# A graph layer and a mixture of experts on one core: who makes the weighted one-hots of the gathered tiles

## The edit

`first_hot` of the first chunk becomes `early_hot` of chunk `s`, and ScalarE calls it in the first five chunks; VectorE makes one-hots in the last chunk alone. The Relu goes over all tiles of a block in one instruction. The two scratch tiles hold three tiles instead of two.

```diff
--- before.py
+++ after.py
@@ -175,8 +175,8 @@
         odd = place("odd", parts["xnT"][1], 2 * D).bitcast(i32).rearrange("p (t d) -> p t d", t=2)
         over = place("over", parts["odd"][1], 4 * D).rearrange("p (i t d) -> p i t d", i=2, t=2)
         eps = sb("eps", [P, 1], f32)
-        apart = sb("apart", [P, POP[0], P], f32)
-        alike = sb("alike", [P, POP[0], P], f32)
+        apart = sb("apart", [P, max(POP[:-1]), P], f32)
+        alike = sb("alike", [P, max(POP[:-1]), P], f32)
         eps_root = sb("eps_root", [P, 1], f32)
         shift = sb("shift", [P, NB, 1], f32)
         stats = sb("stats", [P, UN, 6], f32)
@@ -267,7 +267,7 @@
             "total_ready base_ready var_ready std_ready ln_ready xn_ready tp_ready xt_ready hp_ready h_evac h_stored "
 
             "run_ready rec_ready calm row_ready xr_ready tail_ready rank_ready sort_used sort_done table_ready "
-            "idx_ready hot_ready first_hot_ready agg_done acc_added "
+            "idx_ready hot_ready early_hot_ready agg_done acc_added "
 
             "x2_ready tp2_ready xt2_ready lg_ready lmax_ready exp_ready hote_ready pos_ready place_ready "
             "seat_done seats_ready from_ready row_from_ready x1_out "
@@ -605,25 +605,24 @@
                         act.activation(xr[:, u, :], xT[:, bass.ds(g * UN + u, 1), :], ACT.Copy
                                        ).then_inc(S["xr_ready"], 1)
 
-            def first_hot(g, us):
+            def early_hot(s, g, us):
                 for u in us:
-                    at = TAB[0] + g * (UN * POP[0]) + u * POP[0]
-                    for j in range(POP[0]):
+                    at = TAB[s] + g * (UN * POP[s]) + u * POP[s]
+                    for j in range(POP[s]):
                         act.activation(apart[:, j, :], iota_node[:, :], ACT.Abs,
                                        bias=t_src[:, bass.ds(at + j, 1)], scale=-1.0)
                     act.drain()
-                    for j in range(POP[0]):
-                        act.activation(alike[:, j, :], apart[:, j, :], ACT.Relu, bias=1.0, scale=-1.0)
+                    act.activation(alike[:, 0:POP[s], :], apart[:, 0:POP[s], :], ACT.Relu, bias=1.0, scale=-1.0)
                     act.drain()
-                    for j in range(POP[0]):
+                    for j in range(POP[s]):
                         last = act.activation(hot[:, u * NJ + j, :], alike[:, j, :], ACT.Copy,
                                               scale=t_w[:, bass.ds(at + j, 1)])
-                    last.then_inc(S["first_hot_ready"], 1)
-
-            def index_and_hot(g):
+                    last.then_inc(S["early_hot_ready"], 1)
+
+            def index_and_hot(s, g):
                 for u in range(UN):
-                    index_group(0, g, (u,))
-                    first_hot(g, (u,))
+                    index_group(s, g, (u,))
+                    early_hot(s, g, (u,))
 
             def keep_carried(s):
 
@@ -643,17 +642,13 @@
                 index_group(s, 0, range(0, 2))
                 if s == 0:
                     act.wait_ge(S["h_stored"], NG * 16)
-                    first_hot(0, range(0, 2))
+                early_hot(s, 0, range(0, 2))
                 keep_carried(s)
                 next_records(s + 1)
                 index_group(s, 0, range(2, UN))
-                if s == 0:
-                    first_hot(0, range(2, UN))
+                early_hot(s, 0, range(2, UN))
                 with act.Fori(1, NG) as g:
-                    if s == 0:
-                        index_and_hot(g)
-                    else:
-                        index_group(s, g)
+                    index_and_hot(s, g)
 
             def more(s, k):
                 act.wait_ge(R["table_ready"], k + 1)
@@ -854,7 +849,7 @@
                                          rhs=at_blk[:, c, :], start=False, stop=False)
                 last.then_inc(S["sort_used"], 1)
 
-            def aggregate(Q, n, u, tiles, fetched_tiles, own=None, first=False):
+            def aggregate(Q, n, u, tiles, fetched_tiles, own=None, early=False):
                 pe.wait_ge(Q["acc_added"], n * UN + used(AG, u))
                 if own is not None:
 
@@ -865,10 +860,10 @@
                     pe.matmul(b(AG[u])[:, 0:D], lhsT=ones_row[:, :], rhs=bias_sum[:, :],
                               start=False, stop=False)
                 pe.wait_ge(Q["fetch"][u], fetched_tiles * 16)
-                if first:
-                    pe.wait_ge(S["first_hot_ready"], n * UN + (u + 1))
+                if early:
+                    pe.wait_ge(S["early_hot_ready"], n * UN + (u + 1))
                 else:
-                    pe.wait_ge(Q["hot_ready"], n * UN + (u + 1) - (NB if Q is S else 0))
+                    pe.wait_ge(Q["hot_ready"], n * UN + (u + 1) - ((SC - 1) * NB if Q is S else 0))
                 for j in range(tiles):
                     last = pe.matmul(b(AG[u])[:, 0:D], lhsT=hot[:, u * NJ + j, :],
                                      rhs=fetched[:, u * NJ + j, :],
@@ -881,7 +876,7 @@
                     tiles = TAIL[s] if last and u == UN - 1 else POP[s]
                     ahead = (NG * sum(POP[:s]) if u < UN - 1 else (NG - 1) * sum(POP[:s]) + sum(TAIL[:s]))
                     aggregate(S, g + s * NG, u, tiles, g * POP[s] + (ahead + tiles),
-                              own=g + ((s - 1) * NG + 1) if u == s - 1 else None, first=(s == 0))
+                              own=g + ((s - 1) * NG + 1) if u == s - 1 else None, early=(s < SC - 1))
 
             for t in range(NB + 1):
                 if t < NB:
@@ -1326,10 +1321,8 @@
 
                 g, u = t // UN, t % UN
                 add_block(S, g + s * NG, g, u)
-                if g == NG - 1:
+                if g == NG - 1 and s == SC - 2:
                     hot_block(s + 1, 0, u)
-                elif s > 0:
-                    hot_block(s, g + 1, u)
 
             for s in range(SC - 1):
                 for t in range(NB):
```

## The program it belongs to

```python
def _L0_gnn_ref(x, edge_row, edge_col, edge_val, weight_l, bias_l, weight_r, bias_r):
    h = x @ weight_l
    msgs = edge_val[:, None] * h[edge_col]
    agg = jax.ops.segment_sum(msgs, edge_row, num_segments=N)
    out = agg + bias_l
    out = out + x @ weight_r + bias_r
    return out
...
x = x + _L0_gnn_ref(_layernorm(x, axis=-1), src, dst, edge_weight, ...)
x = x + _L0_ffn_ref(_layernorm(x, axis=-1)[None], ...)[0]
```

## Baseline

| | |
|---|---|
| time before, median of 3 runs | 866.35 us (866.28 to 868.58) |
| the profiled execution: its own time, its span | 865.63 us, 863.9 us |
| TensorE (PE) busy | 689.7 us, 80% |
| VectorE (DVE) busy | 653.7 us, 76% |
| GpSimd (POOL) busy | 520.8 us, 60% |
| ScalarE (ACT) busy | 284.2 us, 33% |
| 440 gathers on GpSimd (L466): busy, idle ahead of them | 421.7 us, 191.3 us |

### Profiler output for the unedited kernel

How to read it: one execution, slowest core, us unless ns; L and a number is a source line. 1 busy time by engine, 2 the same in 40 slices (tenths; PEclk the granted TensorE clock), 3 DMA queues, 4 the chain that set the end, 5 groups by cost and what they waited for, 6 DMA issues and landing times.

```text
span 863.9 us, 14279 instructions
## 1 busy us (share of the span) xinstructions
PE 689.7 (80%) x4538; PEld 560.4 (65%) x4538; DVE 653.7 (76%) x1796; ACT 284.2 (33%) x706; POOL 520.8 (60%) x541
## 2 busy tenths in 40 slices
PE   4895885898769876887678856787783999999995
PEld 3683664576547654766456635676672999999995
DVE  5885999798999998988798855566554676666762
ACT  5569742000100010000000001232241677776661
POOL 6007755777777777777777777777714044444433
PEclk9796798699989998999899987878875999999998
DMA  7122322333333333333333345555523344445510
GB/s 226 63 70 89 104 84 80 104 105 104 106 106 105 105 104 104 106 105 106 102 108 105 104 130 177 166 166 163 166 91 109 125 108 117 113 130 136 142 22 9
DMA packets 52144, 96.41 MB, mean 112 GB/s; under 512 B 10404, under 2 KB 34932, under 8 KB 52084
## 3 DMA queue, kind: packets, MB, share of 16 engines
q0 software_dynamic: 27136, 64.67, 27.3%
q1 hardware_dynamic: 24660, 30.71, 10.8%
q10 hardware_dynamic: 288, 0.26, 0.1%
HBM read 83.06 MB, written 13.76 MB: 112 GB/s over the span
## 4 chain that ended last, share of the span: by engine, by line
PE 50%; DVE 35%; issue 7%; DVEq 3%; DMA 2%; ACT 1%; POOL 1%; ACTq 0%; POOLq 0%
PE bank L873 14%; DVE late L1170 9%; PE bank L1013 7%; PE bank L1014 7%; PE bank L1015 7%; DVE late L305 6%; DVE early L1194 6%; PE ps_sort L853 5%; DVE nodes L1204 3%; PE bank L863 2%; DVE steps L1099 2%; DVE rank L1140 2%; PE bank L865 1%; PE bank L808 1%; DMA landed<-h_rows,idx 1%
## 5 line engine op out<-in xcount | busy, mean ns | idle before, releaser
L466 POOL DMA_INDIRECT landed<-h_rows,idx x440 | 421.7, 959 | 191.3 <-issue 120.4
L873 PE MATMUL bank<-landed,early 128*128 128x256 f32 x880 | 253.2, 435 | 76.3 <-issue 46.9
L873 PEld LDWEIGHTS bank<-landed,early 128*128 128x128 f32 x880 | 178.3, 214 | 126.1 <-issue 70.5
L598 ACT ACTIVATE idx<-t_dst 128x3 uint32 (+4 forms) x150 | 30.2, 203 | 422.6 <-PE bank L873 422.5
L853 PE MATMUL ps_sort<-late 125*128 125x150 bf16 x1650 | 132.0, 231 | 30.7 <-DVE late L1170 29.7
L853 PEld LDWEIGHTS ps_sort<-late 125*128 125x128 bf16 x1650 | 107.8, 98 | 62.6 <-DVE late L1170 55.2
L1170 DVE TENSOR_SCALAR late<-iota_rank,rank 125x512 bf16<-125x512 f16 (+1 forms) x425 | 129.3, 363 | 0.0
L1204 DVE TENSOR_TENSOR nodes<-nodes,bank 128x256 f32<-128x256 f32 x150 | 61.8, 412 | 85.5 <-PE bank L873 84.7
L1194 DVE TENSOR_SCALAR early<-iota_node,t_src,t_w 128x128 f32<-128x128 f32 x400 | 115.7, 358 | 0.0
L490 POOL DMA_INDIRECT landed<-norm_rows,row_from x32 | 33.9, 1059 | 111.0 <-ACT row_from L723 60.9
L1536 DVE TENSOR_TENSOR hid<-early,hid 128x490 fp32r<-128x490 f32 x64 | 42.6, 666 | 48.4 <-ACT early L744 48.3
(11 more groups left out here) (203 smaller groups left out, 1090.6 us busy)
## 6 DMA issues: line engine op xcount, KB each, us to landing
late<-in_L_ffn_w_dram SPq DMA_DIRECT2D x16, 1024.0 KB, 5.3
landed<-h_rows,idx POOLq DMA_INDIRECT x440
h_rows<-early SPq DMA_DIRECT2D x5, 640.0 KB, 3.4
norm_rows<-early SPq DMA_DIRECT2D x5, 640.0 KB, 3.8
nodes<-in_x_dram SPq DMA_DIRECT2D x4, 640.0 KB, 7.3
out_dram<-nodes SPq DMA_DIRECT2D x4, 640.0 KB
nodes<-in_x_dram SPq DMA_DIRECT2D x1, 512.0 KB
out_dram<-nodes SPq DMA_DIRECT2D x1, 512.0 KB
```

The lines of the kernel that those rows point to most:

```text
L466: pool.indirect_dma_start(fetched[:, u * NJ + j, :], None, h_rows, bass.IndirectOffsetOnAxis(ap=idx[:, u, j:j + 1], axis=0)).then_inc(Q["f ...
L873: last = pe.matmul(b(AG[u])[:, 0:D], lhsT=hot[:, u * NJ + j, :], rhs=fetched[:, u * NJ + j, :], start=(j == 0 and own is None), stop=(j == ...
```

## Expected

GpSimd's back-to-back gathers were taken as the bound; 0 to 0.6 us lost after the first chunk against 1 to 2 us gained from less stretched gathers summed to -1 us, giving 865.4 us, 8 in 10 between 862.6 and 868.4.

## Measured

About level: a run takes 0.37% less time than it did.

The kernel after takes 861.64 us (median of 20 runs, 858.72 to 864.24), the kernel before 865.36 us over 20 runs (860.76 to 868.58); the three runs known ahead of the prediction gave 866.35 us. The ratio is 0.9963, with a 95% interval of 0.9954 to 0.9973: faster by 0.37%.

What follows compares the result with a forecast made beforehand.

Steps and rivals of the forecast that it cites:

- within 0.3%: Whole kernel: the predicted time lies within 0.3% of the time before; chance 0.61, against 0.20 faster and 0.19 slower.
- GpSimd is the bound: Over 200 to 520 us: GpSimd issues gathers back to back, one per 1.25 us, never waiting over 0.3 us for an index.
- the one-hots' own time on VectorE, put at 108 us: Chunks two to five: 300 one-hots at about 0.36 us leave VectorE, 27 us a chunk, none on GpSimd's path.
- ScalarE keeps up: Per block of three tiles: ScalarE needs about 3.1 us, GpSimd 3.75 us.
- a loss of up to 0.6 us at the second chunk's start: After the first chunk: third block's indices come after about 5.8 plus 1.2 us, against 7.5 us of gathers; 0 to 0.6 us lost.
- The strongest way to be slower: Four chunk starts: VectorE and TensorE stay as far behind, each start waits some 2 us for third block's indices; 874 us.
- 1 to 2 us from gathers that are less often stretched: Gathers on GpSimd: a gain of 1 to 2 us, as they average 0.955 us against 0.94 at best.
- The starting point: Whole kernel: the time before was taken as 866.35 us, from three runs, and 1 us was taken off it.

## Afterwards

### Why the prediction was wrong

I forecast 865.4 us, 862.6 to 868.4, "within 0.3%" the likeliest; 861.64 us was measured, faster by 0.37%, below the range. The mechanism was named, but as a small term.

**The main cause.** GpSimd sets the pace: from the second chunk's start to the last gather, its gathers follow each other with 0.3 us between them, before and after (in the first chunk's last groups and at the second's start seven of them wait 0.7 to 3.0 us in either kernel). Some of the gathers take longer to issue than their usual 0.945 us, and the records of the traces show which: those that start while VectorE runs one of certain instructions on SBUF, one-hots among them. Of the 49 gathers of 970 ns or more in chunks two to five of the kernel before, 35 end 0.81 to 0.82 us after the end of the VectorE instruction that was running 0.13 us after their start. With 300 one-hots gone from VectorE the stretch of all gathers shrank from 565.14 to 562.10 us and the gathers' busy time in it from 421.74 to 418.60 us, the idle time between those of chunks two to five staying at 89.26 us to the hundredth. With these one-hots left out of the kernel before and made by nobody, the kernel took 861.43 us against 864.00, a ratio of 0.9967, and the same gather times as the kernel after. So what pays is VectorE's relief, through GpSimd; that ScalarE does the work instead costs nothing that the runs show.

**Right: GpSimd is the bound, and the one-hots' own time on VectorE, put at 108 us, is on no path.** 74 us less VectorE work gave 3 us in the gathers' stretch. VectorE turned it into waiting for TensorE (102.8 us from 200 to 520 us, 34.3 before).

**Right: ScalarE keeps up.** I estimated 3.1 us a block; a block took 2.83 us against GpSimd's 3.75.

**Not borne out: a loss of up to 0.6 us at the second chunk's start.** None came; the first gather there waits 3.02 us in both kernels, and no later one waits more than the usual 0.3 us. The strongest way to be slower, some 2 us at four starts for the indices of the third block, did not occur either. With ScalarE making the one-hots and VectorE kept as full as before by one-hots or products that nobody reads, GpSimd did wait 1.0 and 2.3 us more between the gathers of chunks two to five (4.5 us with wider products). At the two long waits with the products as short as the old one-hots, ScalarE had itself stood idle, 3.02 and 0.95 us, until TensorE was through with the slot: it was not behind with its one-hots.

**The step that failed: "1 to 2 us from gathers that are less often stretched".** The mechanism was right and this term of the sum too small: the stretch of all gathers shrank by 3.04 us, 2.37 us of it over chunks two to five, where the one-hots had been. I had put down to the one-hots only a share of the 15 ns by which the mean gather of my window (0.955 us) lies above the shortest (0.94). Over the 293 gathers of these chunks the mean fell by 8 ns (957 to 949 ns).

What I left out of the sum is that the gathers then also meet VectorE's other instructions less often at the wrong moment. Sorted by what VectorE ran 0.13 us after a gather's start, 1.33 of the 2.37 us come from gathers that had met a one-hot; the rest comes almost wholly from gathers that had met three other steps of the sort: the product of two f32 operands in SBUF (0.39), its 16-bit rank rows (0.13), and a bf16 product with rank rows behind it (0.51). With the one-hots replaced in the kernel before by products from PSUM that kept VectorE full, the 59 gathers that met such a product took no longer than usual (0.01 us in all), while those that met the rest of VectorE's work took 2.4 us more than usual, about as before the change (2.2). So the gathers gave back half (279.39 us, between 280.53 and 277.97), and the time was 1.0003 of that before, with an interval of 0.9987 to 1.0019, which cannot tell a half from nothing. These sums are of one profile each, and what the rest of VectorE's work costs hangs on how the two engines fall together: with such products beside ScalarE's one-hots it was 3.4 us, and the gathers took 280.53 us, as long as before the change. Why they fall better with the one-hots gone, beyond VectorE's having more room, stays open.

**The starting point.** I took 1 us off the 866.35 us of three runs. Over 20 runs the kernel before takes 865.36 us, so 1 us of the 3.8 us by which I was off lay there; from 865.36 the same sum would have given 864.4.

The Trainium skill, SBUF — State Buffer, in the section Who interferes with whom, states that VectorE and GpSimd share a pair of SBUF ports, that a `tensor_scalar` can run in a mode that holds the pair, and that a DMA issued by GpSimd then waits with its descriptors; ScalarE has ports of its own. This trace agrees: gathers grow with VectorE's one-hots (280.53 us) and not with ScalarE's (278.16), and 35 of the 49 long ones end 0.81 to 0.82 us after a VectorE instruction does. The same skill, VectorE: DVE Perf Modes, Why PSUM operands drop a tier, states that an operand in PSUM keeps an instruction out of that mode; of the gathers that had a product from PSUM running 0.13 us after their start none took over 0.96 us (59 gathers), while 20 of the 61 that had a one-hot from SBUF there took 970 ns or more and ended 0.81 to 0.82 us after it.

### What to carry to other kernels

Where GpSimd issues transfers back to back and sets the pace, look at the mean of one issue against the shortest: the difference times the count bounds what shorter issues can give, here 14 ns (0.959 less 0.945 us) times 440, some 6 us, of which half was to be had. Then look at what VectorE was running when the long ones began: nearly all of the 3.65 us that the gathers of chunks two to five took above the usual length lay under four kinds of VectorE instruction. Take VectorE work off such a stretch even though VectorE is off the path, and give it to an engine that has time; the gain is bounded by that difference, not by the work moved (6 us here, not 74). Where one engine's instructions hold up another's, count all that the freed engine does at other moments afterwards, not only the instructions that were removed.

### What the runs showed of the hardware

A `tensor_tensor` can stretch a gather too, and by more than a one-hot (in the kernel before no gather that met a one-hot in chunks two to five took over 1.07 us). In the timeline of the kernel before:

```profile
152.02 0.55 DVE L1123 TENSOR_TENSOR steps<-steps 125x375 f32<-125x375 f32 x1
152.16 1.23 POOL L466 DMA_INDIRECT landed<-h_rows,idx  x1 [0.30 <-issue]
...
422.11 0.55 DVE L1123 TENSOR_TENSOR steps<-steps 125x375 f32<-125x375 f32 x1
422.16 1.31 POOL L466 DMA_INDIRECT landed<-h_rows,idx  x1 [0.30 <-issue]
```

Both gathers begin under the product of two f32 operands in SBUF (L1123) and take 1.23 and 1.31 us instead of 0.95; both end 0.81 to 0.82 us after the product does (152.57 and 422.66 us). A `tensor_tensor` with one operand in PSUM, in the same stretch of the sort (L1115), ran 0.13 us into 8 gathers of this kernel and made none of them long (0.01 us above 945 ns in all). The Trainium skill, SBUF — State Buffer, Who interferes with whom, says that a `tensor_tensor` was not seen to stall a DMA issued from GpSimd, and infers why; these two gathers are 0.28 and 0.36 us longer than most, so here the measurement goes against it.
